# Causal attention on one core: four heads in one exponential on narrow diagonal blocks, transposes spread over steps, score blocks released one by one

### What does this kernel compute?

```python
# layer 1: causal attention
q, k, v = ...                                  # H=16, d_k=16
scores = einsum('bhqk,bhsk->bhqs', q, k) / sqrt(16)
scores = where(tril, scores, -inf)
attn = softmax(scores)
x = layernorm(x + einsum('hdv,bhsv->bsd', o_w, einsum('bhqs,bhsk->bhqk', attn, v)))
# layer 2: full attention beside a mixture of 8 experts (top 2)
attn = einsum('bqhd,bkhd->bhqk', q, k) / sqrt(16); attn = softmax(attn)
x = layernorm(x + einsum('bhqk,bkhd->bqhd', attn, v) + moe(x))
```

### What was edited?

In layer 1 a diagonal block of 256 or 128 queries becomes one unit instead of two: its four heads share one pair of banks (two heads in each bank, in columns 0 to 255 and 256 to 511), with one exponential and one masking instruction. A round of layer 1 then has 72 units instead of 80; layer 2 keeps 128. In both layers TensorE waits for one exponential, writes one unit of scores, waits for the next, and so on, instead of waiting for both exponentials of a block first. The four transposes of a finished tile come two steps after its last block instead of one, ahead of the values: in layer 1 two in each of two steps, in layer 2 one in each of four. The order of layer 1's first eight blocks is changed too.

```diff
-        out = [edge[0][0], edge[0][1], below[1][0], below[1][1], edge[0][2], below[1][2], edge[0][3], below[1][3]]
+        out = [edge[0][0], edge[0][1], edge[0][2], below[1][0], edge[0][3], *below[1][1:]]
...
-    NH = 2 * NQ
+    units = [(n, pairs) for n, (t, kb) in enumerate(quads)
+             for pairs in (((0, 1),) if off(t, kb) >= HALF else ((0,), (1,)))]
+    NU = len(units)
+    of_quad = [[u for u, (m, _) in enumerate(units) if m == n] for n in range(NQ)]
...
+    turn_parts = [[] for _ in range(NQ)]
+    for t in range(NT):
+        for p in range(SUB):
+            n = last_quad[t] + 2 + (p // 2 if causal else p)
+            turn_parts[n % NQ].append((n // NQ, t, p))
...
                 # GpSimd
-                                part = prob[:, u % NPR, :, off(t, kb):off(t, kb) + P]
-                                nc.gpsimd.affine_select(part, part, [[0, 2], [1, P]], ALU.is_ge, 0.0, base=0,
+                                part, steps = prob[:, u % NPR, :, w0:w0 + P], [[0, 2], [1, P]]
+                                if len(pairs) == 2:
+                                    both = prob[:, u % NPR, :, :].rearrange("p e (h c) -> p e h c", h=2)
+                                    part, steps = both[:, :, :, w0 - HALF:w0 - HALF + P], [[0, 2], [0, 2], [1, P]]
+                                nc.gpsimd.affine_select(part, part, steps, ALU.is_ge, 0.0, base=0,
                                                         channel_multiplier=-1).then_inc(masked, 1)
...
                 # TensorE
+                def columns(n, pairs, pair):
+                    w0 = off(*quads[n])
+                    return slice(w0, QT) if len(pairs) == 1 else slice(pair * HALF + w0 - HALF, (pair + 1) * HALF)
...
-                    pe.wait_ge(probs_ready, at(r, NH, 2 * n + 2))
-                    for half in range(2):
-                        ahead(r, turn, 2 * n + NSC + half, final)
+                    for u in of_quad[n]:
+                        pe.wait_ge(probs_ready, at(r, NU, u + 1))
+                        ahead(r, turn, u + NSC, final)
+                    for round, t, p in turn_parts[n]:
+                        if not (first and round):
+                            o_turn(r - round, t, p)
                     values(r, n)
-                    if n - EARLY in last_quad:
-                        o_turn(r, last_quad.index(n - EARLY))
...
                 # ScalarE
-                        nc.scalar.activation(prob[:, u % NPR, :, w0:QT], ps[:, sc:sc + 2, w0:QT],
-                                             ACT.Exp, scale=SCALE).then_inc(probs_ready, 1)
+                        to, of = prob[:, u % NPR, :, w0:QT], ps[:, sc:sc + 2, w0:QT]
+                        if len(pairs) == 2:
+                            to, of = (x.rearrange("p e (h c) -> p e h c", h=2)[:, :, :, w0 - HALF:HALF]
+                                      for x in (prob[:, u % NPR, :, :], ps[:, sc:sc + 2, :]))
+                        nc.scalar.activation(to, of, ACT.Exp, scale=SCALE).then_inc(probs_ready, 1)
```

More of the change, by code:

```diff
@@ L66 @@
 NPR = 8
+HALF = QT // 2
 TURNS = 3
 RAW = 5
-EARLY = 1
 N_BLOCKS = B * NT
@@ L683, in attend @@
     NQ = len(quads)
-    NH = 2 * NQ
-    assert TURNS * NH % NSC == 0 and NH % NPR == 0
+    off = lambda t, kb: max(0, kb - SUB * t) * P if causal else 0
+    units = [(n, pairs) for n, (t, kb) in enumerate(quads)
+             for pairs in (((0, 1),) if off(t, kb) >= HALF else ((0,), (1,)))]
+    NU = len(units)
+    of_quad = [[u for u, (m, _) in enumerate(units) if m == n] for n in range(NQ)]
+    edge = [causal and kb >= SUB * t for t, kb in quads]
+    masks_to = [sum(len(of_quad[m]) for m in range(n + 1) if edge[m]) for n in range(NQ)]
+    assert TURNS * NU % NSC == 0 and NU % NPR == 0
     first_quad = [min(n for n, (t, _) in enumerate(quads) if t == u) for u in range(NT)]
@@ L691, in attend @@
     R = B * NG
-    off = lambda t, kb: max(0, kb - SUB * t) * P if causal else 0
+    turn_parts = [[] for _ in range(NQ)]
[3 more added lines that the diff above has]
+            turn_parts[n % NQ].append((n // NQ, t, p))
+    EARLY = max(n for n in range(NQ) for round, _, _ in turn_parts[n] if round) + 1
+    turned_at = [max(round * NQ + n for n in range(NQ) for round, v, _ in turn_parts[n] if v == t) for t in range(NT)]
     with ExitStack() as ctx:
@@ L798, in _ @@
                 def _(pool):
-                    pool.sem_inc(masked, 2 * NKB)
+                    pool.sem_inc(masked, masks_to[-1])
                     with rounds(k, mybir.EngineType.Pool, R) as r:
[L801 to L805, removed]
+                        for u, (n, pairs) in enumerate(units):
+                            if edge[n]:
+                                pool.wait_ge(probs_ready, at(r, NU, u + 1))
                                 pool.sem_inc(mask_due, 1)
-                                part = prob[:, u % NPR, :, off(t, kb):off(t, kb) + P]
-                                nc.gpsimd.affine_select(part, part, [[0, 2], [1, P]], ALU.is_ge, 0.0, base=0,
+                                w0 = off(*quads[n])
[4 more added lines that the diff above has]
+                                nc.gpsimd.affine_select(part, part, steps, ALU.is_ge, 0.0, base=0,
                                                         channel_multiplier=-1).then_inc(masked, 1)
@@ L828, in _ @@
             def _(pe):
-                pe.sem_inc(scores_ready, NH)
+                pe.sem_inc(scores_ready, NU)
                 pe.sem_inc(pv_done, NQ)
@@ L832, in _ @@
                 pe.wait_ge(ones_set, 2)
+                def columns(n, pairs, pair):
+                    w0 = off(*quads[n])
+                    return slice(w0, QT) if len(pairs) == 1 else slice(pair * HALF + w0 - HALF, (pair + 1) * HALF)
                 def scores(r, turn, u):
-                    n, half = u // 2, u % 2
+                    n, pairs = units[u]
                     t, kb = quads[n]
                     w0 = off(t, kb)
-                    if n == first_quad[t] and half == 0:
+                    if n == first_quad[t] and u == of_quad[n][0]:
                         pe.wait_ge(q_loaded[t], at(r, 16 * NQD, 16 * NQD))
-                    if n == first_of_chunk[kb // SUB] and half == 0:
+                    if n == first_of_chunk[kb // SUB] and u == of_quad[n][0]:
                         pe.wait_ge(kv_loaded[kb // SUB], at(r, 16 * NKD, 16 * NKD))
[L843 to L847, removed]
+                    sc = 2 * ((turn * NU + u) % NSC)
+                    for pair in pairs:
+                        for e in range(2):
+                            rows = slice(e * PAIR, e * PAIR + ROWS + 1)
+                            last = nc.tensor.matmul(ps[:, sc + e, columns(n, pairs, pair)],
+                                                    kst[rows, pair, kb * P:(kb + 1) * P],
+                                                    qst[rows, pair, t * QT + w0:(t + 1) * QT], start=True, stop=True)
                     last.then_inc(scores_ready, 1)
@@ L855, in values @@
                         pe.wait_ge(o_read, at(r, OSTEPS * NT, OSTEPS * (t - 1)))
-                    if causal and kb >= SUB * t:
-                        pe.wait_ge(masked, at(r, 2 * NKB, 2 * kb + 2))
+                    if edge[n]:
+                        pe.wait_ge(masked, at(r, masks_to[-1], masks_to[n]))
                     for j in range(G):
+                        u = next(u for u in of_quad[n] if j // 2 in units[u][1])
                         last = nc.tensor.matmul(ps[32 * j:32 * j + VW, 6 + t % 2, w0:QT], vt[:, kb, j, :],
-                                                prob[:, (2 * n + j // 2) % NPR, j % 2, w0:QT],
+                                                prob[:, u % NPR, j % 2, columns(n, units[u][1], j // 2)],
@@ L861, in values, with o_turn @@
                                                 start=n == first_quad[t], stop=n == last_quad[t])
                     last.then_inc(pv_done, 1)
[L864 to L870, removed]
+                def o_turn(r, t, p):
+                    if p == 0:
+                        pe.wait_ge(o_copied, at(r, NT, t + 1))
+                    last = nc.tensor.transpose(ps[:, 6 + t % 2, p * P:(p + 1) * P], o_sb[:, t % 2, p * P:(p + 1) * P],
+                                               k.ident[:, :])
+                    if p == SUB - 1:
+                        last.then_inc(o_turned, 1)
@@ L872, in ahead @@
                 def ahead(r, turn, u, final):
-                    if u < NH:
+                    if u < NU:
                         scores(r, turn, u)
                     elif not final:
-                        scores(r + 1, (turn + 1) % TURNS, u - NH)
-                def step(r, turn, n, final=False):
-                    pe.wait_ge(probs_ready, at(r, NH, 2 * n + 2))
-                    for half in range(2):
-                        ahead(r, turn, 2 * n + NSC + half, final)
-                    values(r, n)
-                    if n - EARLY in last_quad:
```

(48 more changed lines are left out.)

### What did one profiled run look like?

How to read it: one execution, slowest core, us unless ns; L and a number is a source line. 1 busy time by engine, 2 the same in 40 slices (tenths; PEclk the granted TensorE clock), 3 DMA queues, 4 the chain that set the end, 5 groups by cost and what they waited for, 6 DMA issues and landing times. The chain is left out here.

```text
span 4001.6 us, 72512 instructions
## 1 busy us (share of the span) xinstructions
PE 3597.7 (90%) x24512; PEld 1430.3 (36%) x24512; DVE 897.5 (22%) x2342; ACT 3184.1 (80%) x3771; POOL 338.4 (8%) x660
## 2 busy tenths in 40 slices
PE   6649998898999879999989999999999999999997
PEld 5532222222222267877752222222222222222222
DVE  3330001100000058888860000100011000100001
ACT  3339999999999912222129999999999999999998
POOL 2201111211111100000000000000000000000000
PEclk8879999999999989999989999999999999999999
DMA  5662221212121122322220111111011111111110
GB/s 174 200 171 74 57 73 48 67 43 68 46 64 50 31 70 79 88 75 87 71 80 27 28 38 40 53 36 29 23 45 46 38 34 38 38 30 38 34 34 22
DMA packets 257078, 239.08 MB, mean 60 GB/s; under 512 B 156793, under 2 KB 167553, under 8 KB 256641
## 3 DMA queue, kind: packets, MB, share of 16 engines
q1 hardware_dynamic: 254464, 226.58, 20.8%
q0 software_dynamic: 2304, 8.39, 0.6%
HBM read 140.50 MB, written 94.37 MB: 59 GB/s over the span
## 5 line engine op out<-in xcount | busy, mean ns | idle before, releaser
L922 ACT ACTIVATE prob<-ps 128x1024 f32<-128x1024 f32 (+3 forms) x3328 | 2929.2, 1067 | 87.4 <-PE ps L846 59.0
L859 PE MATMUL ps<-prob,v_keys 128*17 128x512 f32 (+2 forms) x13312 | 1673.2, 574 | 5.1 <-POOL prob L808 3.9
L846 PE MATMUL ps<-q_stack,k_stack 49*128 49x512 f32 (+3 forms) x6656 | 1183.1, 434 | 256.7 <-ACT prob L922 100.1
L846 PEld LDWEIGHTS ps<-q_stack,k_stack 49*128 49x128 f32 x6656 | 498.8, 185 | 1594.1 <-ACT prob L922 1526.8
L976 DVE COPY o_sb<-ps 128x512 f32<-128x512 f32 x128 | 88.5, 691 | 2461.1 <-PE ps L859 2461.1
L859 PEld LDWEIGHTS ps<-prob,v_keys 128*17 128x17 f32 x13312 | 220.8, 95 | 572.7 <-issue 534.6
L808 POOL TENSOR_SCALAR_AFFINE_SELECT prob<-prob 128x256 f32<-128x256 f32 x512 | 213.1, 416 | 959.7 <-ACT prob L922 952.4
L1414 DVE SCALAR_TENSOR_TENSOR x<-ps,comb,x 128x256 f32<-128x256 f32 x464 | 223.4, 482 | 31.5 <-PE ps L90 11.2
L90 PE MATMUL ps<-we_high,x1t_high 128*128 128x512 f32 x512 | 207.7, 406 | 7.4 <-DVE x L1414 7.4
L90 PE MATMUL ps<-we_low,x1t_high 128*128 128x512 f32 x512 | 202.1, 395 | 0.0
L1271 ACT ACTIVATE x1t_high<-ps 128x512 fp32r<-128x512 f32 x32 | 17.4, 595 | 214.4 <-PE ps L1158 214.4
(11 more groups left out here) (121 smaller groups left out, 2054.1 us busy)
## 6 DMA issues: line engine op xcount, KB each, us to landing
q_parts<-part SPq DMA_DIRECT2D x128, 256.0 KB
k_parts<-part SPq DMA_DIRECT2D x128, 256.0 KB
k_stack<-k_parts SPq DMA_DIRECT2D x256, 128.0 KB, 2.8
q_stack<-q_parts SPq DMA_DIRECT2D x256, 128.0 KB
v_ones<-v SPq DMA_DIRECT2D x128, 136.0 KB, 4.5
v_keys<-v_ones SPq DMA_DIRECT2D x128, 136.0 KB, 3.1
k_stack<-k_parts SPq DMA_DIRECT2D x256, 64.0 KB, 2.7
q_stack<-q_parts SPq DMA_DIRECT2D x256, 64.0 KB
```

The costliest lines, as they stand in the source:

```text
L846: last = nc.tensor.matmul(ps[:, sc + e, w0:QT], kst[rows, half, kb * P:(kb + 1) * P], qst[rows, half, t * QT + w0:(t + 1) * QT], start=Tru ...
L859: last = nc.tensor.matmul(ps[32 * j:32 * j + VW, 6 + t % 2, w0:QT], vt[:, kb, j, :], prob[:, (2 * n + j // 2) % NPR, j % 2, w0:QT], start= ...
L922: nc.scalar.activation(prob[:, u % NPR, :, w0:QT], ps[:, sc:sc + 2, w0:QT], ACT.Exp, scale=SCALE).then_inc(probs_ready, 1)
```

### How long did it take before?

| | |
|---|---|
| median of 3 runs | 4006.32 us |
| the profiled execution's own time | 4003.18 us |
| its span (first to last instruction) | 4001.6 us |
| mean granted TensorE clock | 0.977 |
| PE (matmuls) busy | 3597.7 us, 90% |
| ACT busy | 3184.1 us, 80% |
| DVE busy | 897.5 us, 22% |
| POOL busy | 338.4 us, 8% |

### What was predicted before the run?

The prediction took ScalarE's exponentials to bound both attentions. From 4006 us it took 30 us for merged exponentials and 18 us of layer 1's idle time, giving 3958 us, stated as 3960 us with a range of 3932 to 3988.

### Faster or slower?

The edit saved 2.5% of the run time.

The kernel after takes 3903.82 us (median of 4 runs), before it 4005.40 us (median of 4, beside it on the same chip): a ratio of 0.9752, with a 95% interval of 0.9735 to 0.9769. It is faster by about 100 us, more than the 46 us forecast and outside the range of 3932 to 3988 us.

What follows compares the result with a forecast made beforehand.

Steps and rivals of the forecast that it cites:

- First term: Layer 1's 128 narrow blocks: merging two exponentials into one gains 10 + 20 = 30 us, all on ScalarE's path.
- Second term: ScalarE's idle time in layer 1: about 18 of 58 us go, with TensorE's busy share reaching about layer 2's 94.5%.
- Layer 2: 0 to 4 us: Layer 2: ScalarE is busy 798.0 of 800 us, so changed waits or transposes gain only 0 to 4 us.
- The rival to a slower end: Merged blocks' masks, perhaps 0.8 us, stall TensorE 0.5 us on each of 128 blocks: 4040 us; chance of slower 0.06.

### Why was the prediction wrong?

**Direction and place were right, the size was not.** The kernel went from 4005.4 to 3903.8 us, where 3960 us was forecast. From the first to the last exponential, causal layer 1 went from 1103.4 to 1018.1 us, 85 us, and layer 2 from 1894.9 to 1881.0 us, 14 us; the stage between them is 4 us longer.

**The main cause** is that ScalarE no longer starves behind narrow diagonal blocks. Merging their two units into one, alone, brought 61 us (4000.0 to 3939.4 us) and cut the stalls of a round of layer 1 from six to two. A narrow unit of 256 elements lasts 0.4 us yet holds one of three pairs of score banks; TensorE's next step of values and scores (1.05 and 0.73 us) is longer than what two such units and a wide one leave it. Merged, the pair of banks of a narrow block holds twice the work. That it is the banks is read from the timeline and not from a run of its own: merging also joins the two masks of a block and shifts the step in which TensorE writes scores ahead. The masks are not it (the values' weight loads waited 35.7 us for them before and 31.0 us with merging alone); the shift was not tried by itself.

**First term: 30 us for 128 exponentials fewer, "all on ScalarE's path".** This step failed. With merged banks and masks but two exponentials for each merged unit, the kernel took 3904.2 us, by ratio 3 us more than with one. The price came from busy time divided by count, 0.388 us for 256 elements and 0.614 for 512, of instructions behind which ScalarE was about to starve. Where the next one is ready, the steps are 0.27 and 0.48 us. The gain of merging is real and twice the term, but it comes through scores that are ready in time and hardly through fewer instructions.

**Second term: 18 of 58 us of idle time.** The 58 us were right: ScalarE was idle for 60.2 us in layer 1. But 45 us of them went, not 18. The step took the share of TensorE, 94.5% in layer 2, as the most that layer 1 could reach. After the change TensorE is busy for 99.6% of layer 1, with the same 7922 matmuls, and for 799.3 of 800 us in layer 2, with 0.6% more of them than before (5348 against 5316, 2200 to 3000 us). The busy share of before was no ceiling.

**A part that the sum did not have.** ScalarE's busy time in layer 1 fell by 40 us, from 1044.3 to 1004.2, at the same number of columns, and fewer instructions explain only about 6 of them (128 x 0.05 us). An exponential of 1024 elements is shown 1.02 us long when no other is ready behind it, and with one ready the next starts 0.917 us after it; scores that come up to 0.1 us late leave no idle time at all. The starvation was larger than the idle time by that much at each such place, and the term should have been read from the length of a round: 69.03 us before, against 72 exponentials that need 62.7 us when fed.

**Layer 2: 0 to 4 us, since ScalarE was busy 798.0 of 800 us.** It gave 14 us, for the same reason: 7 us of idle time and 7 us of busy time. Its long stretches went from 0.9226 us an exponential (1318.45 us for 1429) to 0.9167 (1776.60 for 1938), 12 us over 2,048. Own waits bring this even with the transposes together (0.917), spread transposes without own waits bring a part of it (0.919), and merging alone, which does not touch layer 2, still has 0.922.

**The rival to a slower end: a longer mask that stalls TensorE, 4040 us.** The mask of a merged block of 512 elements took 0.64 us, not 0.8, and the values hardly waited for it: 8.7 us in 300 us of layer 1 in the weight loads of the values, against 11.9 before. The mechanism was possible, and its size was not there.

**What the parts need of each other.** Own waits alone brought only 15 us: 25 in layer 1, while layer 2 lost 10. Undone in the kernel after, they cost 32 us. Undoing the spread transposes cost 38 us, and undoing the new order 29 us. These do not add up to 100 with merging's 61, because they work in company. In layer 2 own waits cost 10 us where a loop body of TensorE ends with the four transposes, and gain 8 us (1888.8 to 1881.0) where it does not. In layer 1 merging, own waits and spread transposes with the old order of blocks took 1042.4 us, no less than merging alone; TensorE's values then waited 28.5 us for VectorE to read the bank, and with the new order layer 1 took 1018.1 us. The prediction gave the order no weight at all.

**Left open:** why TensorE stops for 3.0 to 3.7 us at the end of a loop body when the transposes are its last work and waits are taken one by one. The trace shows only that it waits for no other engine, and that it repeats every 357 us or so, the length of three rounds, which is one body of its loop. The Trainium skill, "Runtime: NRT & Kernel Launch", Instruction fetch mechanics, says that a taken branch whose target is not in the current window forces a fetch by DMA before execution goes on; that fits the place, but the kernel after, whose loop body ends four steps later, takes its branch too and shows no such stop in layer 2, so this was not shown.

### What carries over to other kernels?

Where a few buffers rotate between two engines, count what they hold in time of the consumer and not in units: small units should share a buffer, so that what lies ready outlasts the producer's longest stretch of other work. Judge starvation by the period of a round against the start-to-start times of fed instructions: a busy share of 99.75% still left 0.6% to gain. And do not take an engine's busy share for the most that it can reach: TensorE's 94.5% in layer 2 became 99.9%. When transposes or the like are moved later, look at who frees the bank that they hold, and change the order of the work with them.

### What did the runs show of the hardware?

ScalarE's exponentials from PSUM to SBUF, with the next one ready, start 0.917 us apart at 1024 elements on average (median 0.904), 0.48 at 512 and 0.26 to 0.27 at 256, while their shown lengths are from 1.02, 0.59 and 0.38 us up. 128 instructions more at the same number of columns cost 3 us by ratio, within the uncertainty of the runs. The masking instruction on GpSimd took 0.41 us for 256 elements and 0.64 us for 512. With one arrangement of TensorE's stream, each body of its loop in layer 2 ended with 3.0 to 3.7 us without work and without any wait for another engine; with another it did not.
